# One semaphore wait of GpSimd in a bidirectional WKV stage: released by the fourth VectorE half-operation instead of the third

## The edit

In GpSimd's loop the wait ahead of L409 names prev_ok instead of prek_ok, with the same count. It is fulfilled when VectorE has done both g halves of tile i-1 (its fourth half-operation) instead of both gfk halves (its third). The wait on prev_ok ahead of L416, which was there before, stays.

```diff
@@ -405,7 +405,7 @@
                         n = i - 2
                         wait(pool, l1_ok, n + 1)
                         wait(pool, l2_ok, n + 1)
-                        wait(pool, prek_ok, 2 * min(i, NT))
+                        wait(pool, prev_ok, 2 * min(i, NT))
                         nc.gpsimd.tensor_tensor(den[n % 2], den[n % 2], rbuf[n % 3], ALU.add).then_inc(s_ok, 1)
                     if i < NT:
                         r = rbuf[i % 3]
```

## The computation

```python
tf = sigmoid(sum(time_emb, -1))[:, None, None]
decay = exp(-exp(w))[None, :] * (0.5 + 0.5 * tf[:, :, 0])
ek = exp(minimum(k, 30.0))
ekv = ek * v                                   # here v is k
def step(carry, x):
    a, b = carry
    ekv_t, ek_t = x
    a = a * decay + ekv_t
    b = b * decay + ek_t
    return ((a, b), (a, b))
nf, df = scan(step, 0, (ekv, ek))              # over T, forward
nb, db = scan(step, 0, (ekv, ek), reverse)     # over T, backward
euk = exp(minimum(u + k, 30.0))
num = nf + nb - ekv + euk * v
den = df + db - ek + euk
out = sigmoid(r) * (num / maximum(den, 1e-08)) * (0.8 + 0.2 * tf)
...
```

## Where the time went without the edit

| | |
|---|---|
| time, median of 3 (range) | 1091.82 us (1089.35 to 1093.35) |
| the profiled execution: time, span | 1089.35 us, 1087.5 us |
| mean granted TensorE clock | 0.984 |
| busy in the span | PE 1016.5 us, DVE 744.5, ACT 592.4, POOL 456.4 |
| busy in the 280 us from 80 to 360 us | PE 278.97 us, DVE 280.00, ACT 243.27, POOL 266.12 |

### Its profile

How to read it: one execution, slowest core, us unless ns; L and a number is a source line. 1 busy time by engine, 2 the same in 40 slices (tenths; PEclk the granted TensorE clock), 3 DMA queues, 4 the chain that set the end, 5 groups by cost and what they waited for, 6 DMA issues and landing times. The chain is left out here.

```text
span 1087.5 us, 14367 instructions
## 1 busy us (share of the span) xinstructions
PE 1016.5 (93%) x4784; PEld 576.4 (53%) x4784; DVE 744.5 (68%) x1024; ACT 592.4 (54%) x977; POOL 456.4 (42%) x212
## 2 busy tenths in 40 slices
PE   2999999999999878989999999997899899999995
PEld 0444444444444424566666666665245666666663
DVE  5999999999999533645555555554335566666664
ACT  3888888888888601535555555556014323333323
POOL 7899999999999210001111111111100033333333
PEclk9999999999999989999999999999799999999998
DMA  4466565656564489844466575543898566868664
GB/s 141 154 187 200 181 207 176 211 171 215 168 215 153 134 325 378 282 155 176 174 222 212 188 237 192 178 157 136 315 382 272 189 216 234 291 228 295 220 228 154
DMA packets 122142, 232.38 MB, mean 214 GB/s; under 512 B 8162, under 2 KB 83042, under 8 KB 119012
## 3 DMA queue, kind: packets, MB, share of 16 engines
q1 hardware_dynamic: 121444, 229.54, 61.6%
q0 software_dynamic: 640, 2.10, 0.6%
HBM read 139.32 MB, written 92.28 MB: 213 GB/s over the span
## 5 line engine op out<-in xcount | busy, mean ns | idle before, releaser
L975 PE MATMUL bank<-work 128*128 128x256 f32 (+1 forms) x1024 | 244.4, 382 | 7.8 <-PEq L564 4.5
L1004 PE MATMUL bank<-work 128*128 128x512 f32 (+1 forms) x512 | 230.3, 592 | 2.1 <-ACT work L1106 1.3
L975 PEld LDWEIGHTS bank<-work 128*128 128x128 f32 x1024 | 187.2, 190 | 44.9 <-issue 25.0
L1166 POOL TENSOR_TENSOR work<-work 128x1024 f32<-128x1024 f32 x32 | 75.4, 2358 | 236.4 <-DVE work L1088 236.4
L1156 POOL COPY xres<-work 128x1024 f32<-128x1024 f32 x32 | 33.3, 1040 | 332.9 <-DVE work L1088 332.9
L424 PE MATMUL bank<-work,ident 128*128 128x512 f32 x256 | 126.9, 619 | 23.9 <-DVE work L339 22.8
L1004 PEld LDWEIGHTS bank<-work 128*128 128x128 f32 x512 | 97.1, 190 | 97.6 <-issue 91.8
L1039 DVE TENSOR_TENSOR work<-bank,sbias 128x256 f32<-128x256 f32 x64 | 27.2, 425 | 152.1 <-PE bank L975 152.1
L409 POOL TENSOR_TENSOR work<-work 128x1024 f32<-128x1024 f32 x32 | 85.2, 2661 | 22.9 <-ACT work L324 8.2
L403 POOL TENSOR_SCALAR work<-work 128x1024 f32<-128x1024 f32 x32 | 89.0, 2783 | 4.0 <-DMA work<-in_kT 1.3
L424 PE MATMUL bank<-work 128*128 128x511 f32 x192 | 90.4, 594 | 0.0
(11 more groups left out here) (161 smaller groups left out, 1607.1 us busy)
## 6 DMA issues: line engine op xcount, KB each, us to landing
work<-in_kT SPq DMA_DIRECT2D x32, 512.0 KB, 3.7
work<-in_xT SPq DMA_DIRECT2D x32, 512.0 KB, 3.9
x0T_scratch<-work SPq DMA_DIRECT2D x32, 512.0 KB, 3.2
x_natural_scratch<-xres SPq DMA_DIRECT2D x32, 512.0 KB, 5.1
work<-x0T_scratch SPq DMA_DIRECT2D x32, 512.0 KB, 4.4
x_natural_scratch<-work SPq DMA_DIRECT2D x32, 512.0 KB, 2.8
x1T_scratch<-work SPq DMA_DIRECT2D x32, 512.0 KB, 2.7
work<-x1T_scratch SPq DMA_DIRECT2D x32, 512.0 KB, 4.9
```

What stands on the lines that cost most here:

```text
L975: last = nc.tensor.matmul(ps_s[p], xTb[p][:, c, :], Amat[:, i, :, c * 32:c * 32 + 32], start=(c == 0), stop=(c == NC - 1))
L1004: last = nc.tensor.matmul(ps_o[:, cols], attT[:, k * P:(k + 1) * P], Bmat[k][:, i, cols], start=(k == 0), stop=(k == 1), skip_group_check= ...
L1166: nc.gpsimd.tensor_tensor(x1s[p], x1s[p], xo[p], ALU.add).then_inc(fin, 1)
```

## Measured

Run time went up by 0.93%.

The kernel after takes 1101.17 us (median of 5 runs, 1098.13 to 1104.37) against 1091.9 us before: a ratio of 1.0093 with a 95% interval of 1.0076 to 1.011, slower by about 9.3 us. The interval lies clear of 1, so the loss is real, and it is under 1%. The profiled execution has a span of 1098.1 us at a granted TensorE clock of 0.981.

The account below looks back on a forecast made before the run. The prediction took a first-stage loop through GpSimd and VectorE as the bound: 29 turns x 0.32 = 9.3 us, less 0.3, plus 0.3, about 9 us slower. It forecast 1100.9 us, within 1096 to 1104.

Parts of the forecast that it names:

- VectorE is busy all the time and yet not simply the bound: First stage, tiles 0 to 31: VectorE never idles, but its first half (L331) takes 1.12 us instead of 0.74, held up 0.38.
- the turn is a loop through GpSimd: First stage: third half, L409, GpSimd's work to L403, then release of the next first half; 10.94 us, the measured turn.
- The step from the third half to L409: First term of the first-stage loop: GpSimd's addition L409 starts 0.17 us after VectorE's third half ends.
- the wait costs 0.66 us and half of it comes back: L409 waits 0.66 us longer, for the fourth half, but runs 0.34 us shorter; the loop grows by 0.32 us.
- about 29 turns: First-stage turns that each lose 0.32 us, together 9.3 us before two small corrections.
- 0.3 us less for the three turns with extra VectorE work: Correction to the first stage's 9.3 us loss: three turns with additional VectorE work take 0.3 us off it.
- 0.3 us more at the stage's end: Correction to the first stage's loss: 0.3 us added at the end of that stage.
- the first half is held up by some 0.7 us instead of 0.38: VectorE's first half (L331) in the first stage: hold-up rises from 0.38 to some 0.7 us, so VectorE carries the loss.
- the clamp leads it by 0.1 to 0.2 us: GpSimd's next L403 still starts ahead of VectorE's first half, by about 0.1 to 0.2 us instead of 0.46.
- The other side that it named: First half's hold-up is fixed, VectorE's own 10.95 us bounds the turn, time stays 1092 us; chance of same 0.14.

## Review

### Why the prediction was right

The measured time, 1101.17 us against 1091.9 us before (ratio 1.0093, 1.0076 to 1.011), comes from one loop through GpSimd and VectorE in the first stage, whose turn grew from 10.95 to 11.27 us. GpSimd starts its addition L409 after a half of VectorE's, works through to its next clamp L403, and VectorE's first half of the next tile can't get on until 0.84 us after that clamp started. The later release of L409 moves L403 back, and the first half with it. Reading that half's second operand from PSUM instead of SBUF (the decay2 column in place of the real values, so the work keeps its size and the result is another) took the kernel after from 1101.17 to 1085.68 us and its turn to 10.71 us, with GpSimd's clamp starting 0.27 us ahead of the half in both: the hold-up is the cause, not VectorE's own work.

Point by point:

- That VectorE is busy all the time and yet not simply the bound: right. It was busy for 280.00 of 280 us by the profile of the kernel before, but one of its four equal halves took 1.12 us and the others 0.74. With that half's operand moved to PSUM in the kernel before, the turn fell to 10.56 us: VectorE's own work, and 0.39 us less than the turn of before. It fell so far only in part of the turns. In the others it was 10.65 us, which is TensorE's own turn, so the gain was 0.30 us a turn on the average (9.14 us in all).
- That the turn is a loop through GpSimd: right, and the profile's idle column misleads here. GpSimd showed 0.32 us of idle time ahead of each addition in the kernel before. An added GpSimd memset that took 0.33 us from start to start lengthened the turn from 10.95 to 11.25 us, and the kernel took 1100.19 us. The idle time is a wait for a half that GpSimd's own clamp had held back, so it isn't slack. The step from the third half to L409 was incomplete without harm: ScalarE's second logarithm of the tile (L324) ended at the same 96.42 us as the third half, and the profile names it as the releaser of L409 in 9 of the 32 turns.
- That the wait costs 0.66 us and half of it comes back, since L409 then no longer runs into the fourth half: right. L409 went from 2.71 to 2.36 us, and the turn grew by 0.66 - 0.35 = 0.31; 0.32 was measured.
- That about 29 turns, with 0.3 us less for the three turns with extra VectorE work and 0.3 us more at the stage's end, make 9 us: the sum was right, as the first stage ended 9.14 us later, and one small term stood in the wrong place. From one x0T (L381) to the next, the three turns took 11.05 us before and about 11.26 after, so they lost 0.1 us less each, as forecast. The 0.3 us came at the stage's start: the first x0T started at 36.14 us instead of 35.78, and the last two turns together took 19.51 us instead of 19.57.
- That the first half is held up by some 0.7 us instead of 0.38, and the clamp leads it by 0.1 to 0.2 us: this step was off. The first half took 1.31 us, a hold-up of 0.57 us, and the clamp led it by 0.27 us. The prediction left out a second place where the same thing happens: GpSimd's clamp L413 now starts 0.77 us before VectorE's product L348 (1.09 us before the change), and the product is held by 0.14 us (1.33 instead of 1.19). The sum stayed right because the loop's length is set by GpSimd's chain. What VectorE loses in all is fixed at 0.32 us a turn, however it is split. With the operands of the first half and of the product both in PSUM, the kernel after took 1083.58 us and the product 1.19 us.
- The other side that it named, that the hold-up is a fixed cost and the time stays at 1092 us: the runs rule it out. The first half took 0.74, 1.12, 1.31 and 1.42 us as the clamp's start moved or its operand did, while its work stayed the same size.

ScalarE and TensorE had no part in the loss. Their waits for VectorE and GpSimd grew (ScalarE's exponential L300 waited 16.8 us for L409 in the kernel after, 3.8 us before), but with these paths as they were and only VectorE's two operands moved to PSUM, the loss was gone.

What isn't settled: with the first half's operand in PSUM in the kernel before, the stages behind took 5.0 us longer, at a mean granted clock of 0.978 instead of 0.984. No run took that apart. Nor did a run separate the place of the new operand from its shape: it was one column in PSUM, read over and over. One row speaks for the place. In the kernel before, VectorE's denominator L390, with a full-size operand of 1024 columns in PSUM and one in SBUF, was running when the clamp L403 started (103.81 against 104.46 us), and neither was longer than elsewhere (1.19 and 2.76 us), while a GpSimd addition that started during a half with both operands in SBUF was held.

### What to carry to other kernels

If one of several equal instructions of a fully busy engine is longer than its neighbours, the engine is waiting inside it. Find the other engine's instruction whose start, plus a constant, gives the moment it goes on, and check whether the two form a loop. In such a loop the idle time of the other engine is no slack, and a wait moved by one step costs that step, less whatever stall it avoids. Where VectorE and GpSimd work side by side, an operand in PSUM can free VectorE from such hold-ups: here that was worth 0.39 us of a turn of 10.95. Before counting on it for every turn, look for the next bound: TensorE's own turn of 10.65 us took back 0.09 of the 0.39 in part of the turns.

### What the runs showed of the hardware

- GpSimd's 1024-element clamp held a VectorE instruction with two SBUF operands only until 0.84 us after its start, though its record is 2.76 us long. The figure was 0.84 us in the kernels before and after; with the memset it was also 0.84 (the half that started at 95.27 and took 1.42 went on at 95.27 + 1.42 - 0.74 = 95.95, and the clamp had started at 95.11). For the product and the other clamp, L413, it was 0.91 us (102.48 + 0.14 - 101.71). That GpSimd fetches its operand during this time is a reading; no run shows what it does then.
- The same instruction with its second operand in PSUM wasn't held at all: 0.74 us, started 0.27 us after the clamp.
- It works the other way too: in the kernel before, a GpSimd addition that started 0.25 us into VectorE's fourth half (96.59 against 96.34) took 2.71 us, and 2.36 us in the kernel after, where it started behind the half. It was held by 0.35 us, until 0.60 us into the half. The addition of 2.37 us at 31.24 in the kernel before had started just 0.60 us into a half, which by its record (30.64 us, 0.74 long) ended only at 31.38.

The Trainium skill, page "SBUF — State Buffer", section "Who interferes with whom", says that a VectorE instruction with two SBUF inputs contends with a GpSimd instruction that reads SBUF, and that one with at most one SBUF input, outside the 2-port perf modes, does not. The Trainium skill, same page, section "SBUF: two separate sides", says that the one that starts first keeps the shared ports for its whole instruction. The runs here agree on who is held and on the way out through PSUM. On the length they differ: VectorE went on 0.84 us into a clamp recorded as 2.76 us, and its second and third halves, started at 95.01 and 95.68 inside that record (93.51 to 96.27), took their usual 0.74 us. So by the records the hold isn't as long as the instruction. With a hold of 2.76 us, the first half of the kernel before would have waited 93.51 + 2.76 - 93.97 = 2.30 us instead of 0.38.
